# Sort keys from products with the centre column, and an earlier ranking, in a scanning kernel

## The chip, the core and the metric

The kernel runs on one core of one Trainium2 chip. The metric is device time in microseconds (us): the median over runs of the whole program.

## The reference, cut to what matters

Thirty-two images of 96 channels and 48x48 positions pass through two layers. The first mixes positions by a selective scan; its positions are sorted by their cosine similarity to the centre position before the scan, and put back afterwards. The second layer, a deformable convolution with its own feed-forward, is the kernel's pass two and is not touched here.

```python
x_conv = silu(dwconv2d(x_feat, conv2d_w, conv2d_b))
xf = x_conv.reshape(b, D, L)                                  # D = 96, L = 2304
xn = xf / maximum(norm(xf, axis=1), 1e-12)
cn = cf / maximum(norm(cf, axis=1), 1e-12)                    # cf: the centre position
sim = einsum('bdl,bd->bl', xn, cn)
sort_idx = argsort(-sim, axis=1); inv_idx = argsort(sort_idx, axis=1)
xseq = take_along_axis(xf, sort_idx)
...                                                           # dt, B, C from xseq; both directions
h = exp(dt * A) * h + (dt * x) * B;  y = sum(C * h)           # the scan, N = 16 states
y = take_along_axis(y, inv_idx)
out = layernorm(y) * gamma + beta + silu(batchnorm(dwconv2d(x_conv, local_w, local_b)))
```

## The kernel before, in words

**Laps and steps.** Pass one goes through the images in laps. A lap works at four images at once, one stage of each: E, the end of image i (gather of the scanned rows, norm over channels, turning back); S, the scan of image i+1; O, the ordering of image i+2 with its local convolution; N, norm, projection and convolution of image i+3. Twenty-nine laps are full, one by itself and 28 in a loop of two groups of 14; at both ends there are laps with some of the stages only. A lap has 72 steps, six rounds of twelve, and each engine's program runs through the steps in order, doing at each what the step lists. All engines issue in order, so the order of the text is the order of the work; semaphores between engines are counted.

**The scan's step.** PE replicates a row of B into PSUM (L750), DVE multiplies the drive in place (L1141, `drives`) and scans 128x768 elements (L1157), ACT has made the decay (L972), POOL multiplies the states by C (`hc`, L1383), and PE adds them up three steps later (L761). Beside that, at fixed steps, PE makes dt and bc from the sorted rows (`DT_AT`, `BC_AT`), ACT and POOL make the softplus and its parts (`mag` L1306, `rel` L1311, `one_e` L1316 on POOL, L911 to L926 on ACT), POOL splits B into a high and a low part (`rest`, L1320), which ACT's `lower` (L946) copies to bq, and SP spreads dt and dt*x over the partitions (L616, 12 transfers of each).

**The ordering (O).** In steps 0 to 5 PE turns the six chunks of 384 positions into rows (L825), ACT copies them to `rows` (L1017). In step 6 PE replicates the centre's row over the partitions (L831), ACT copies it beside the others as a nineteenth tile (L1022) and squares all (L1026); DVE sums the squares (L1206), ACT takes the root (L1029, with a change of its table and back), DVE inverts and multiplies the rows to unit length (L1209 to L1213), subtracts the centre's (L1215), ACT squares the differences (L1033), DVE sums them (L1220). The result `dist` orders the positions (step 14). From `O_REP` = 15 on PE and ACT replicate `dist` as columns of `sim`. From `O_CMP` = 26 on DVE compares one tile of 128 positions a step with all later positions (L1248, 2304 columns for tile 0 and 128 fewer for each tile), POOL settles ties within the tile (L1345, L1348), and PE counts the comparisons into ranks a step later (L853, L856). DVE takes the ranks in two parts, in steps 33 and 45 (`O_RANK`), as `rank_o` and a second copy `rank_s`; POOL scatters the rows to their sorted places, one tile a step in steps 34 to 39 and two a step in 46 to 51 (L1330). At step 57 SP loads them (`LOAD_ROWS`).

**The end (E).** From step 7 on POOL gathers the scanned rows by `rank_e`, two tiles a step (L1369), into `ended`, which lies in the memory of `cmp`. In step 17 DVE waits for the last gather, and copies `rank_s` to `rank_e` for the next lap (L1289); ACT squares what was gathered (L1062), DVE sums it in step 18 (L1265) and finishes the norm in step 20 (L1268); in steps 23 to 25 PE turns the result back. `NORM` = 46 and `CONV` = 52 are the first steps of N's norm and convolution.

## Time and profile before

| | us |
|---|---|
| median of three runs | 18420.75 |
| lowest and highest run | 18383.95, 18424.49 |
| the profiled execution, span of the trace | 17175.7 |
| one full lap of pass one in it (drive of step 0, 2142.16, to that of the next lap) | 306.98 |

| engine | busy us | share of the span |
|---|---|---|
| PE, TensorE matmul | 12732.8 | 74% |
| PEld, TensorE weight load (beside PE) | 6059.9 | 35% |
| DVE, VectorE | 14514.2 | 85% |
| ACT, ScalarE | 8968.6 | 52% |
| POOL, GpSimd | 12401.2 | 72% |

The profiled execution has no separate time; the span runs from the first to the last instruction that the profiler recorded, and the times of the runs are some 1245 us longer. The shares are means over two passes that have little in common. A line such as L1248 is a line of the kernel; an entry of a list in time has the start from the beginning of the span, the duration, the engine, the line, the operation, the output and the inputs with their shapes, and in square brackets the idle time of the engine before it and what ended that.

### The profile page before, as it was taken

To read this page: it belongs to the slowest core of one execution; us is meant where nothing else is said; L and a number is where in the kernel's file an instruction comes from. 1 tells how busy PE (TensorE), PEld (TensorE's weight loads), DVE (VectorE), ACT (ScalarE), POOL (GpSimd) and SP (SyncE) were. 2 spreads that over 40 slices of the span, in tenths; PEclk is the share of its full clock that TensorE was granted. 3 is DMA by queue.
4 is the path that set the end of the run, shared out by engine and by line. 5 is a ranking of instruction groups with operands and counts; after the bars stand their busy time and mean duration, and the time that the engine had idled before them with its cause. 6 is when DMAs were issued, how large, how long until landed. Compare 5 with 4: busy or idle time off the path is not lost. (4 is left out here: it accounts for less than half of the span.)

```text
span 17175.7 us, 183440 instructions
## 1 busy us (share of the span) xinstructions
PE 12732.8 (74%) x51055; PEld 6059.9 (35%) x51055; DVE 14514.2 (85%) x19220; ACT 8968.6 (52%) x16380; POOL 12401.2 (72%) x10756
## 2 busy tenths in 40 slices
PE   6777777777777777777787646777777777777776
PEld 3333333333333333333333312333333333333333
DVE  5888888888888888888888855988898989899998
ACT  4555655656556555565565534444444444444443
POOL 3777777777777777777777744777777777777776
PEclk9999998999999998999999867888888888888887
DMA  2333333333433333333433335666666666666665
GB/s 55 94 97 96 99 100 98 99 95 96 104 94 95 101 98 98 98 98 99 101 97 95 96 90 137 186 187 186 186 188 185 186 192 188 188 188 186 187 188 155
DMA packets 1297936, 2234.90 MB, mean 130 GB/s; under 512 B 713341, under 2 KB 759125, under 8 KB 1284629
## 3 DMA queue, kind: packets, MB, share of 16 engines
q1 hardware_dynamic: 896022, 1090.20, 25.1%
q0 software_dynamic: 368640, 1076.24, 22.3%
q10 hardware_dynamic: 32256, 56.64, 1.1%
q8 instruction: 425, 6.96, 0.2%
q14 instruction: 593, 4.86, 0.1%
HBM read 1493.27 MB, written 275.76 MB: 103 GB/s over the span
## 5 line engine op out<-in xcount | busy, mean ns | idle before, releaser
L1623 POOL DMA_INDIRECT G<-corners,idx x5184 | 4964.2, 958 | 1992.1 <-issue 1554.4
L1383 POOL TENSOR_TENSOR hc<-h,crep 128x768 f32<-128x768 f32 x2304 | 4176.4, 1815 | 2206.5 <-DVE h L1157 1233.9
L1141 DVE TENSOR_TENSOR ps<-dxr,ps 128x768 f32<-128x768 f32 x2304 | 2186.3, 949 | 1041.2 <-PE ps L750 1024.9
L1157 DVE TENSOR_TENSOR_SCAN h<-decay,carry,ps 128x768 f32<-128x768 f32 x1536 | 2776.4, 1808 | 145.5 <-ACT decay L972 85.3
L761 PE MATMUL ps<-hc,sel 128*96 128x512 f32 (+1 forms) x6144 | 2581.8, 548 | 353.4 <-POOL hc L1383 198.7
L972 ACT ACTIVATE decay<-dtr,a_neg 128x768 f32<-128x768 f32 x2304 | 2117.8, 926 | 348.2 <-DVE h L1157 332.8
L750 PE MATMUL ps<-bq,pick 128*128 128x512 bf16 (+1 forms) x4608 | 1233.8, 353 | 991.3 <-DVE h L1157 806.1
L1912 DVE TENSOR_TENSOR G<-G,ps 128x1152 f32<-128x1152 f32 (+1 forms) x1152 | 1724.7, 1497 | 0.0
L761 PEld LDWEIGHTS ps<-hc,sel 128*96 128x96 f32 x6144 | 1022.7, 182 | 1608.1 <-issue 1204.8
L1654 PE MATMUL ps<-cols_t,w_def 128*96 128x384 f32 x3456 | 1342.5, 550 | 178.3 <-ACT prow L1842 172.2
L869 PE MATMUL ps<-xcp,w_local 128*96 128x384 f32 x3456 | 1436.8, 538 | 40.7 <-POOL xcp L1357 39.2
L1925 DVE TENSOR_TENSOR ps<-ps,G 128x384 f32<-128x384 f32 (+1 forms) x2304 | 1407.4, 611 | 47.1
L1157 DVE TENSOR_TENSOR_SCAN h<-decay,ps 128x768 f32<-128x768 f32 x768 | 1342.2, 1748 | 32.3 <-ACT decay L972 2.5
L980 ACT ACTIVATE carry<-h 128x1 f32<-128x1 f32 x1536 | 303.0, 197 | 1934.4 <-DVE h L1157 1932.8
L810 PE MATMUL ps<-xnp,w_conv 128*96 128x384 f32 x3456 | 1292.6, 513 | 24.5 <-ACT x_in L1009 22.3
L1797 ACT ACTIVATE sq<-ps 96x384 f32<-96x384 f32 x576 | 280.1, 486 | 1944.1 <-PE ps L1661 1944.1
L1641 PE MATMUL ps<-ident,G 128*128 128x128 f32 x5184 | 1005.9, 311 | 94.2 <-DVE G L1927 93.1
L750 PEld LDWEIGHTS ps<-bq,pick 128*128 128x128 bf16 x4608 | 377.7, 101 | 1803.2 <-DVE h L1157 923.5
L1791 ACT ACTIVATE cols_t<-ps 128x512 f32<-128x512 f32 (+1 forms) x1728 | 832.8, 483 | 324.2 <-PE ps L1641 323.1
L1641 PEld LDWEIGHTS ps<-ident,G 128*128 128x128 f32 x5184 | 764.0, 162 | 466.6 <-issue 282.9
L1654 PEld LDWEIGHTS ps<-cols_t,w_def 128*96 128x96 f32 x3456 | 626.5, 187 | 831.3 <-issue 598.1
L1686 PE MATMUL ps<-hq,w2q 128*96 128x384 fp8e5 x1152 | 312.0, 389 | 773.8 <-ACT rs L1805 489.4
(243 smaller groups left out, 23803.3 us busy)
## 6 DMA issues: line engine op xcount, KB each, us to landing
crep<-c_rows SPq DMA_DIRECT2D x3072, 96.0 KB
dtr<-rel SPq DMA_DIRECT2D x2304, 96.0 KB, 2.2
dxr<-one_e SPq DMA_DIRECT2D x2304, 96.0 KB
corners<-prow SPq DMA_DIRECT2D x1536, 72.0 KB
G<-corners,idx POOLq DMA_INDIRECT x5184
x_in<-in_x SPq DMA_DIRECT2D x32, 864.0 KB, 6.6
local_all<-local_c ACTq DMA_DIRECT2D x192, 144.0 KB
sim<-sorted_rows SPq DMA_DIRECT2D x32, 864.0 KB, 6.8
```

The source lines that it names most:

```text
L750: m = pe.matmul(wide(bank_of("step", s), P)[:, a:b], Wt["pick"][:, ng, :], M["tall"]["bq"][:, q % 2, a:b], start=True, stop=True)
L761: m = pe.matmul(wide(BY, C)[:, a:b], Wt["sel"][:, cg, :], hc[:, v % HC, a:b], start=(v % ROUND == 0), stop=(v % ROUND == ROUND - 1))
L869: m = pe.matmul(ps[0:C, BV, 0:CH], Wt["w_local"][:, t, :], M["tall"]["xcp"][:, 8 * c + t // 3:8 * c + t // 3 + 8, t % 3:t % 3 + W], start= ...
L972: act.activation(decay[:, s % 3, :], dtr[:, q % 2, cg, :], ACT.Exp, scale=Wt["a_neg"][:, direction(q)[0], ng, cg:cg + 1]).then_inc(S["s_de ...
L1141: dve.tensor_tensor(drive, dxr[:, q % 2, cg, :], drive, ALU.mult).then_inc(S["s_drive"], 1)
L1157: dve.tensor_tensor_scan(along(h[:, v % HR, :], k), along(decay[:, v % 3, :], k), along(wide(bank_of("step", v % STEPS), P), k), first, AL ...
L1383: pool.tensor_tensor(hc[:, v % HC, :], h[:, v % HR, :], crep[:, g % CRING, :], ALU.mult).then_inc(S["s_weighted"], 1)
L1623: pool.indirect_dma_start(M["G"][:, slot(g), k, :], None, table(r), bass.IndirectOffsetOnAxis(M["idx"][side(r)][:, t, k:k + 1], 0)).then_i ...
L1641: m = pe.transpose(ps[:, BT + n % 2, (k % 4) * P:(k % 4 + 1) * P], M["G"][:, slot(t - 1), k, 0:P], ident[:])
L1654: m = pe.matmul(ps[0:C, BN, 0:CH], Wt["w_def"][:, k, :], M["cols"][:, of_e(w)[1] % 2, k, :], start=(k == 0), stop=(k == TAPS - 1))
L1912: dve.tensor_tensor(rows[:, :, 1:], rows[:, :, 1:], by[:, :, 1:].unsqueeze(3).to_broadcast([P, n, CORNERS - 1, C]), ALU.mult).then_inc(S[" ...
L1925: dve.tensor_tensor(acc[:, 0:n], acc[:, 0:n], rows[:, :, q], ALU.add).then_inc(S["p_half"], 1)
```

## The change

**Keys as products.** In steps 0 to 5 PE multiplies each tile of positions with the centre's column (`products`) and, one step later, the squares of the tile with a column of ones (`lengths`): one-column fp32 matmuls, 36 a lap. ACT makes the squares, 96x384 a step. At step 6 DVE takes the maximum with a floor, at 7 ACT makes the inverse root by Ln and Exp, at 8 DVE multiplies by three small operations on 128x18. The centre's row as a nineteenth tile, its replicate, both large squares, the root with its table, the multiply, the subtraction and both sums of rows leave the kernel.

**Steps.** `O_REP` goes from 15 to 9 and `O_CMP` from 26 to 19. With that `O_RANK` goes from 33 and 45 to 26 and 38, and the scatters from 34 to 39 and 46 to 51 (two a step) to 32 to 37 and 39 to 50, one a step. `NORM` and `CONV` keep their 46 and 52. ACT's `lower` comes seven steps after its bc instead of five.

**Ranks and memory.** The ranks lie in two buffers, taken by the parity of the lap, so DVE's copies `rank_s` and `rank_e` go, and its wait for the gather in step 17 with them; the wait stands ahead of the first ranks in step 26. `ended` lies in `unit`, the squares of E in the memory of `cmp`, and the waits follow.

```diff
-O_REP = O_DIST + 9
-O_CMP = 26
+O_REP = O_DIST + 3
+O_CMP = 19
-O_SCATTER = {**{O_RANK[0] + 1 + i: (i,) for i in range(6)},
-             **{O_RANK[1] + 1 + i: (6 + 2 * i, 7 + 2 * i) for i in range(6)}}
+O_SCATTER = {**{O_RANK[0] + 6 + i: (i,) for i in range(6)},
+             **{O_RANK[1] + 1 + i: (6 + i,) for i in range(12)}}
...
-    srows = unit[:, 0:NT, :]
+    srows = ended = unit
-    ended = M["cmp"][:].rearrange("p a l -> p (a l)").bitcast(F32)[:, 0:NT * C].rearrange("p (t c) -> p t c", c=C)
+    e_squares = M["cmp"][:].rearrange("p a l -> p (a l)").bitcast(F32)[:, 0:NT * C].rearrange("p (t c) -> p t c", c=C)
+    x_squares = sim[0:C, :]
+    products, lengths, inv_x, sq_x = (ps[:, BS, CH + 32 * i:CH + 32 * i + NT] for i in range(4))
+    rank = lambda: M["rank"][:, (parity + lap[0]) % 2]
...
+            def square_lengths(c):
+                pe.wait_ge(S["o_square"], past("o_square") + c + 1)
+                for t in range(TPC * c, TPC * (c + 1)):
+                    m = pe.matmul(lengths[:, t:t + 1], x_squares[:, t * P:(t + 1) * P], Wt["ones"][0:C, 0:1], start=True,
+                                  stop=True)
+                return m
...
+                    for t in range(TPC * s, TPC * (s + 1)):
+                        pe.matmul(products[:, t:t + 1], x[:, t * P:(t + 1) * P], x[:, CENTRE:CENTRE + 1], start=True,
+                                  stop=True)
+                    if s >= 1:
+                        square_lengths(s - 1)
...
-                    pe.matmul(ps[:, BS, 0:C], x[:, CENTRE:CENTRE + 1].to_broadcast([C, P]), ident[0:C, 0:C], start=True,
-                              stop=True).then_inc(S["o_centre"], 1)
+                    square_lengths(NCH - 1).then_inc(S["o_products"], 1)
...
+                    act.activation(x_squares[:, chunk(s)], x[:, chunk(s)], ACT.Square).then_inc(S["o_square"], 1)
...
-                    act.activation(unit[:], rows[:], ACT.Square).then_inc(S["o_rowsq"], 1)
-                if s == O_DIST + 3:
                     act.wait_ge(S["o_len"], past("o_len") + 1)
-                    act.activation(M["rlen"][:], M["rlen"][:], ACT.Sqrt).then_inc(S["o_root"], 1)
-                    act.preload_act_table_set("natural_log_exp_and_others")
-                if s == O_DIST + 6:
-                    act.wait_ge(S["o_diff"], past("o_diff") + 1)
-                    act.activation(unit[:, 0:NT, :], unit[:, 0:NT, :], ACT.Square).then_inc(S["o_diffsq"], 1)
+                    step(act.activation(M["root_x"][:], M["rlen"][:], ACT.Ln))
+                    step(act.activation(inv_x, M["root_x"][:], ACT.Exp, scale=-0.5))
+                    act.activation(sq_x, inv_x, ACT.Square).then_inc(S["o_inv"], 1)
...
-                    if O:
-                        act.wait_ge(S["o_dist"], past("o_dist") + 1)
-                    act.activation(unit[:, 0:NT, :], ended, ACT.Square).then_inc(S["e_sq"], 1)
+                    if lap[0]:
+                        act.wait_ge(S["o_ranked"], past("o_ranked"))
+                    act.activation(e_squares, ended[:], ACT.Square).then_inc(S["e_sq"], 1)
...
-                if s - 5 in bc_at:
-                    lower(bc_at[s - 5])
+                if s - 7 in bc_at:
+                    lower(bc_at[s - 7])
...
-                    dve.tensor_reduce(rlen[:], unit[:], AX.X, ALU.add).then_inc(S["o_len"], 1)
...
-                    step(dve.tensor_tensor(unit[:], rows[:], across(length), ALU.mult))
-                if s == O_DIST + 5:
-                    dve.tensor_tensor(unit[:, 0:NT, :], unit[:, 0:NT, :],
-                                      unit[:, CEN_TILE:CEN_TILE + 1, :].to_broadcast([P, NT, C]),
-                                      ALU.subtract).then_inc(S["o_diff"], 1)
...
-                    step(dve.tensor_reduce(apart, unit[:, 0:NT, :], AX.X, ALU.add))
...
+                    dve.tensor_scalar(rlen[:], lengths, 1e-24, None, ALU.max).then_inc(S["o_len"], 1)
+                    step(dve.tensor_tensor(root_x[:], rlen[:], sq_x, ALU.mult))
+                    step(dve.scalar_tensor_tensor(out=root_x[:], in0=root_x[:], scalar=-3.0, in1=inv_x,
+                                                  op0=ALU.add, op1=ALU.mult))
+                    dve.tensor_tensor(dist[:], root_x[:], products, ALU.mult).then_inc(S["o_dist"], 1)
...
+                    if j == 0 and E:
+                        dve.wait_ge(S["e_gather"], past("e_gather") + 16 * NT)
...
-                    step(dve.tensor_tensor(M["rank_o"][:, tiles], ps[:, BS, tiles], M["not_after"][:, tiles],
-                                           ALU.subtract))
-                    dve.tensor_copy(M["rank_s"][:, tiles], M["rank_o"][:, tiles]).then_inc(S["o_rank"], 1)
+                    dve.tensor_tensor(rank()[:, tiles], ps[:, BS, tiles], M["not_after"][:, tiles],
+                                      ALU.subtract).then_inc(S["o_rank"], 1)
...
-                if Sc and s == E_NORM:
-                    if E:
-                        dve.wait_ge(S["e_gather"], past("e_gather") + 16 * NT)
...
-                    dve.tensor_copy(M["rank_e"][:], M["rank_s"][:]).then_inc(S["r_kept"], 1)
...
-                            pool.wait_ge(S["o_ranked"], past("o_ranked"))
-                            pool.wait_ge(S["r_kept"], past("r_kept"))
+                            pool.wait_ge(S["e_back"], past("e_back"))
```

## Rows read from the trace of the kernel before

**Rows 1.** The page: span, and busy time, share and instructions of each engine.

```profile
span 17175.7 us, 183440 instructions
...
PE 12732.8 (74%) x51055; PEld 6059.9 (35%) x51055; DVE 14514.2 (85%) x19220; ACT 8968.6 (52%) x16380; POOL 12401.2 (72%) x10756
```

**Rows 2.** Stretches of one lap: length, busy (instructions) PE, PEld, DVE, ACT, POOL; PEclk, DMA, GB/s.

```profile
2142.16:2164.06 21.90, 19.96 (x92) 10.11 (x91) 18.56 (x17) 14.56 (x27) 10.89 (x6) 1.00 0.37 101
2164.06:2223.08 59.02, 44.86 (x141) 20.82 (x140) 51.76 (x44) 32.11 (x50) 51.81 (x36) 0.91 0.46 111
2223.08:2272.26 49.18, 38.39 (x203) 19.55 (x201) 45.28 (x38) 29.38 (x56) 29.89 (x22) 1.00 0.38 100
2272.26:2319.68 47.42, 32.73 (x171) 15.29 (x170) 44.73 (x48) 17.50 (x25) 41.56 (x40) 0.79 0.36 92
2319.68:2350.06 30.38, 20.27 (x69) 8.39 (x68) 21.31 (x26) 11.55 (x20) 24.20 (x20) 0.81 0.44 108
...
2372.55:2449.14 76.59, 64.71 (x292) 30.32 (x293) 61.51 (x58) 58.89 (x82) 53.83 (x37) 1.00 0.43 103
```

**Rows 3.** List in time, PE and its loads: start, duration, operation, shapes, idle before.

```profile
2155.77 1.42 PEld L719 LDWEIGHTS ps<-centring,y 96*128 96x128 f32 x12 [0.65 <-issue]
...
2160.79 0.50 PE L750 MATMUL ps<-bq,pick 128*128 128x512 bf16 x2 [0.74 <-ACT unit L956]
...
2257.52 0.56 PE L856 MATMUL ps<-one,cmp 128*128 128x1 bf16 x17
```

**Rows 4.** List in time, DVE, steps 11 to 18.

```profile
2182.95 3.89 DVE L1215 TENSOR_TENSOR unit<-unit 128x1728 f32<-128x1728 f32 x1
...
2216.54 0.35 DVE L1289 COPY rank_e<-rank_s 128x18 int32<-128x18 int32 x1 [4.52 <-DMA cmp<-scan_rows,rank_e]
2216.92 1.81 DVE L1157 TENSOR_TENSOR_SCAN h<-decay,carry,ps 128x768 f32<-128x768 f32 x1
...
2219.50 1.94 DVE L1265 TENSOR_REDUCE var_y<-unit 128x18 f32<-128x1728 f32 x1
```

**Rows 5.** List in time, POOL, step 6.

```profile
2164.22 1.82 POOL L1383 TENSOR_TENSOR hc<-h,crep 128x768 f32<-128x768 f32 x1 [1.60 <-DVE h L1157]
```

**Rows 6.** Stretch of steps 6 to 18 in the last lap (no ordering); columns as above.

```profile
9906.25:9962.98 56.73, 34.77 (x86) 13.30 (x86) 39.43 (x33) 22.78 (x37) 49.58 (x36) 0.79 0.35 91
```

**Rows 7.** List in time, DVE, step 17 of the last lap.

```profile
9956.44 0.34 DVE L1289 COPY rank_e<-rank_s 128x18 int32<-128x18 int32 x1 [6.46 <-DMA cmp<-scan_rows,rank_e]
```

**Rows 8.** List in time, ACT, steps 17, 46 and 56.

```profile
2216.54 1.64 ACT L1062 ACTIVATE unit<-cmp 128x1728 f32<-128x1728 f32 x1 [3.42 <-DMA cmp<-scan_rows,rank_e]
...
2346.55 0.94 ACT L922 ACTIVATE one_e<-mag,ones 96x768 f32<-96x768 f32 x1 [2.19 <-DMA dxr<-one_e]
...
2388.25 0.84 ACT L946 ACTIVATE bq<-rest 32x768 bf16<-32x768 f32 x1 [3.52 <-POOL rest L1320]
```

**Rows 9.** List in time, DVE, steps 26 and 43: comparisons and a drive.

```profile
2249.90 0.96 DVE L1141 TENSOR_TENSOR ps<-dxr,ps 128x768 f32<-128x768 f32 x1 [1.06 <-PE ps L750]
2250.77 2.61 DVE L1248 TENSOR_SCALAR_CACHE_REDUCE cmp<-sim,dist 128x2304 bf16<-128x2304 f32 x1
...
2331.59 0.34 DVE L1248 TENSOR_SCALAR_CACHE_REDUCE cmp<-sim,dist 128x128 bf16<-128x128 f32 x1
```

**Rows 10.** List in time, POOL, steps 30 to 42.

```profile
2272.42 1.81 POOL L1383 TENSOR_TENSOR hc<-h,crep 128x768 f32<-128x768 f32 x1 [1.76 <-DVE h L1157]
...
2287.96 1.81 POOL L1383 TENSOR_TENSOR hc<-h,crep 128x768 f32<-128x768 f32 x1
...
2294.69 1.81 POOL L1383 TENSOR_TENSOR hc<-h,crep 128x768 f32<-128x768 f32 x1 [0.92 <-DVE h L1157]
...
2298.90 1.82 POOL L1383 TENSOR_TENSOR hc<-h,crep 128x768 f32<-128x768 f32 x1
...
2327.05 1.80 POOL L1311 TENSOR_TENSOR rel<-rel,mag 96x768 f32<-96x768 f32 x1
```

**Rows 11.** List in time, SP's queue, step 41: the first spread.

```profile
2328.88 7.72 SPq L616 DMA_DIRECT2D dtr<-rel  x12
```

More of the change, by code:

```diff
@@ L549, in pass_one @@
     each = dict.fromkeys(["n_ctr", "n_sq", "n_var", "n_inv", "n_xn", "n_conv", "n_silu", "n_pad", "o_turned", "o_rep",
-                          "o_sim", "o_lconv", "o_local", "o_stats"], NCH)
-    each.update(dict.fromkeys(["o_centre", "o_rowsq", "o_len", "o_root", "o_diff", "o_diffsq", "o_dist",
-                               "e_sq", "e_var", "e_root", "e_inv", "r_kept"], 1))
+                          "o_sim", "o_lconv", "o_local", "o_stats", "o_rows", "o_square"], NCH)
+    each.update(dict.fromkeys(["o_products", "o_len", "o_inv", "o_dist", "e_sq", "e_var", "e_root", "e_inv"], 1))
     each.update(dict.fromkeys(["o_cmp", "o_tie", "o_same", "o_ranked"], NT))
@@ L668, in _ @@
                         sp.wait_ge(S["o_turned"], past("o_turned") + NCH)
-                        sp.wait_ge(S["o_centre"], past("o_centre") + 1)
+                        sp.wait_ge(S["o_products"], past("o_products") + 1)
                     if i:
@@ L950, in rows_of @@
                 act.wait_ge(S["s_yturned"], past("s_yturned") + i + 1)
-                if O and not (E and i == 0):
-                    act.wait_ge(S["o_dist"], past("o_dist") + 1)
+                if E:
+                    act.wait_ge(S["e_back"], past("e_back") + (NSC if i else 0))
                 at = wide(bank_of("back", i), P, 1024)
@@ L1013, in order @@
                 if s < NCH:
+                    if s == 0 and lap[0]:
+                        act.wait_ge(S["n_silu"], past("n_silu"))
+                        act.wait_ge(S["s_turned"], past("s_turned"))
+                        act.wait_ge(S["o_scatter"], past("o_scatter"))
+                    act.activation(x_squares[:, chunk(s)], x[:, chunk(s)], ACT.Square).then_inc(S["o_square"], 1)
                     act.wait_ge(S["o_turned"], past("o_turned") + s + 1)
-                    if s == 0 and lap[0]:
-                        act.wait_ge(S["o_scatter"], past("o_scatter"))
                     act.activation(rows[:, TPC * s:TPC * (s + 1), :],
@@ L1200, in order @@
             def order(s):
-                rlen, flag, dist = M["rlen"], M["flag"], M["dist"]
-                length, apart = ps[:, BS, CH:CH + NT + 1], ps[:, BS, CH + P // 2:CH + P // 2 + NT]
-                across = lambda ap: ap.unsqueeze(2).to_broadcast([P, ap.shape[1], C])
+                rlen, root_x, dist = M["rlen"], M["root_x"], M["dist"]
+                if s == O_DIST:
+                    dve.wait_ge(S["o_products"], past("o_products") + 1)
+                    dve.tensor_scalar(rlen[:], lengths, 1e-24, None, ALU.max).then_inc(S["o_len"], 1)
@@ L1204, in order @@
                 if s == O_DIST + 2:
-                    dve.wait_ge(S["o_rowsq"], past("o_rowsq") + 1)
-                    dve.tensor_reduce(rlen[:], unit[:], AX.X, ALU.add).then_inc(S["o_len"], 1)
-                if s == O_DIST + 4:
-                    dve.wait_ge(S["o_root"], past("o_root") + 1)
-                    step(dve.tensor_scalar(length, rlen[:], 1e-12, None, ALU.max))
-                    dve.tensor_scalar(flag[:], length, 1e-12, None, ALU.is_le)
-                    step(dve.reciprocal(length, length))
-                    step(dve.tensor_tensor(unit[:], rows[:], across(length), ALU.mult))
@@ L1214, in order @@
-                if s == O_DIST + 5:
-                    dve.tensor_tensor(unit[:, 0:NT, :], unit[:, 0:NT, :],
-                                      unit[:, CEN_TILE:CEN_TILE + 1, :].to_broadcast([P, NT, C]),
-                                      ALU.subtract).then_inc(S["o_diff"], 1)
-                if s == O_DIST + 7:
-                    dve.wait_ge(S["o_diffsq"], past("o_diffsq") + 1)
-                    step(dve.tensor_reduce(apart, unit[:, 0:NT, :], AX.X, ALU.add))
-                if s == O_DIST + 8:
-                    step(dve.tensor_tensor(apart, apart, flag[:, 0:NT], ALU.add))
-                    step(dve.tensor_scalar(flag[:, CEN_TILE:], flag[:, CEN_TILE:], -1.0, 1.0, ALU.mult, ALU.add))
-                    dve.tensor_scalar(dist[:], apart, flag[:, CEN_TILE:], None, ALU.mult).then_inc(S["o_dist"], 1)
+                    dve.wait_ge(S["o_inv"], past("o_inv") + 1)
@@ L1243, in order @@
                         if E:
-                            dve.wait_ge(S["e_back"], past("e_back") + NSC)
+                            dve.wait_ge(S["e_var"], past("e_var") + 1)
                     if t >= 2:
@@ L1264, in end @@
                     dve.wait_ge(S["e_sq"], past("e_sq") + 1)
-                    dve.tensor_reduce(var_y[:], unit[:, 0:NT, :], AX.X, ALU.add).then_inc(S["e_var"], 1)
+                    dve.tensor_reduce(var_y[:], e_squares, AX.X, ALU.add).then_inc(S["e_var"], 1)
                 if n == 3:
```

51 lines of the change are left out of this document (21 added, 30 removed).

## Prediction, made before the changed kernel ran

> **What bounds the kernel now.** I read the page first, then pass one image by image. The page says that no engine is full: VectorE (DVE) 85%, GpSimd (POOL) 72%, TensorE (PE) 74% [rows 1]. That average hides stages with different limits, so the view that counts is the busy time of each engine in stretches of one lap, cut at the starts of the `drives` of steps 0, 6, 19, 30, 40 and 53, with steps 47 to 52 left out [rows 2]. The reader is to look in each row for the engine nearest to the length: in steps 0 to 5 PE (19.96 of 21.90 us), in 6 to 18 POOL and DVE level (51.81 and 51.76 of 59.02), in 19 to 29 DVE (45.28 of 49.18), in 30 to 39 DVE and POOL (44.73 and 41.56 of 47.42), in 40 to 46 none (POOL 24.20 of 30.38), in 53 to 71 PE (64.71 of 76.59). The lap is 306.98 us, and 29 of these full laps make up most of pass one; pass two isn't touched. Then I read each engine's list in time for what stands at the end of its waits.
>
> **The change, stretch by stretch.** A PE pass is one weight load with its matmul. An fp32 product is two of them.
>
> *Steps 0 to 5.* Each of six chunks gets three `products` and, a step later, three `lengths`: 6 fp32 matmuls with one column, 12 passes a step in steps 1 to 5. The nearest row has the same stationary shape, 96x128 fp32: 12 loads in 1.42 us, 0.118 a pass [rows 3], so 1.42 us a step. PE runs without a break here; one gap of 0.74 us behind ACT [rows 3] takes some of it in step 4. Step 1's share is hidden; steps 2 to 4 pay 1.42, 1.1 and 0.5: **+3.0**. From below, the rank matmuls, 17 with one bf16 column each, took 0.56 us, 0.033 a pass [rows 3]: then the cost is about +0.5. From above, load and product one after the other, 0.118 + 0.033 a pass, give 1.8 a step and +4.2. I take 0.118: it is the row with the same operand. The six squares on ACT add some 2.7 to 14.56 us of 21.90 [rows 2] and fit.
>
> The Trainium skill ("TensorE: Matmul & The Clock Gate", section "Back-to-back issue gap") lists an isolated matmul of 1 to 64 columns at its issue floor of about 25 ns, which by itself would make the six products of a step a matter of 0.3 us and this term about +0.5. Its section "LDWEIGHTS (loading the stationary operand)" says that loading takes the columns over 1.2, about 107 ns for 128 columns; the load row agrees (0.118), the rank row doesn't (0.033). The first rule would give rival B's time, the second the forecast's.
>
> *Steps 6 to 18.* The change takes most here: a multiply, two sums of rows and a subtraction that took 3.89 us beside POOL [rows 4], and ACT's two squares and two table loads. DVE's wait of 4.52 us in step 17 for the last gather [rows 4] moves to step 18, behind ACT's square. But POOL works without a break from 2164.22 until that gather [rows 5], whatever DVE does. The trace holds the trial: the last lap has no ordering, DVE is busy 39.43 us in these steps, and they still take 56.73 [rows 6]; there DVE waits 6.46 for the same gather [rows 7]. The gather lands 52.4 us after step 6 begins (2216.54 - 2164.06 [rows 2, 4]), in the last lap 50.2 after (9956.44 - 9906.25 [rows 6, 7]). Behind the landing come ACT's square, 1.64 [rows 8], DVE's sum of rows, 1.94, and a scan, 1.81 [rows 4]: 50.2 + 5.3 = 55.5, small overlaps taken off. **-3.5** (bounds 0, if POOL's list is all that counts, and -8, if the gather comes forward with DVE).
>
> *Steps 19 to 29.* The comparisons start seven steps earlier. Tile 0 took 2.61 us, the last 0.34 [rows 9]: 0.133 less for each tile. Tiles 0 to 3 are here now, 0 to 10 afterwards; with all shifted, tiles 4 to 10 come in, 7 x 2.53 - 0.133 x 49 = 11.2 net of the overlap. DVE had waits here, up to 1.06 us in four steps that had no comparison, for the replicate on PE [rows 9], some 3.5 together; the comparisons can hide in them. All hidden gives +7, none +10.5 (with 0.7 saved elsewhere). I take **+8.0**, nearer to hidden, since in the steps that have a comparison now the drive waits for nothing.
>
> *Steps 30 to 39.* DVE loses tiles 4 to 13 and gets 11 to 17: 44.73 falls to about 35. Nothing of that comes out directly, because POOL has 41.56 here. From hc of step 29 at 2272.42 to hc of step 32 at 2287.96 POOL has softplus, ties and hc end to end [rows 10]: 15.54, unchanged. Then four steps with a tie and a scatter at 4.21 each (2294.69 to 2298.90 [rows 10]): 32.4 at hc of step 36. From there three steps remain, each a drive of 0.96 [rows 9] and a scan of 1.81 [rows 4], with bc's eviction on ACT (about 0.8, like bq's [rows 8]) and the remainder on DVE (about 0.95, like a drive) between them: estimated at 10.1, together 42.6, **-4.8** (bounds -1, if ties and scatters are as dense as now, and -9, DVE's own reduction).
>
> *Steps 40 to 46.* Seven scatters come in, four comparisons and ties go out. DVE is freed for nothing: the chain runs POOL rel at 2327.05 [rows 10], SP's 12 dtr spreads, 7.72 us [rows 11], then 12 dxr, and ACT's one_e waits for their landing at 2346.55 [rows 8]. Up to rel's end POOL has two hc, mag, a scatter and rel: estimated at 8.5 from the 1.80 of each. From rel's end (2328.85) to the drive of step 47 it takes 21.2 now; with one tie less ahead of hc and no comparison, 20.8: 29.3, **-1.1** (bounds -4 and 0). Queue by queue: on POOL, scatters in steps 39 to 50 stand ahead of hc and softplus, on SP nothing is moved past but the load of x, which waits for `o_products` at step 9, long done.
>
> *Steps 47 to 52.* Scatters thin out on POOL, and nothing else changes there: **0**.
>
> *Steps 53 to 71.* ACT's `lower` is moved two steps back. It waited 3.52 us for POOL's rest at 2388.25 [rows 8] and held up the unit copies and the convolution behind it. **-1.5** (bounds 0, if PE is full anyway, and -2.2).
>
> The two buffers of ranks, the smaller `rows` and the first gather's wait on e_back cost nothing: what they wait for is dozens of steps old. The wait that the change adds, DVE's rank at step 26 on the gather, comes nine steps after that gather's landing.
>
> The sum per lap: 3.0 - 3.5 + 8.0 - 4.8 - 1.1 + 0 - 1.5 = +0.1, times 29 = +3. At the ends the lap that has only ordering and norm loses its chain of row passes, once: five of 1.64 to 1.94 us by the rows of that size [rows 4, 8], about -8. Together -5. The profiled execution's span is 17175.7 us [rows 1], the median of the runs 18420.75, 1245 above; I leave that difference as it is. **Forecast: 18,415 us**, no change that a measurement can tell (some 0.2%, or 37 us). Its own range is 18,370 to 18,460.
>
> **The rivals.**
> **B, the products are cheap.** A pass at 0.033 instead of 0.118, as in the rank row. Then 2.5 us less per lap, 72 in all: 18,345. It decides below 0.06 us a pass. For it speaks that moving one column needs no array time; against it that the load row has the same shape of operand.
> **C, the comparisons collide with the end of the image before: slower.** In steps 19 to 28 PE also has e's normalise and transposes back (steps 23 to 25), the convolution and order's rank matmuls, and ACT the ends' copies. If PE's and ACT's work between two drives exceeds DVE's 4.4 to 5.2 us, the waits for the replicate stay whole beside the comparisons: +10.5 instead of +8.0, and root_y's two operations don't shorten, 0.9 more: +3.4 a lap, 99 us in all, 18,515. It decides from that point on; PE's 38.39 of 49.18 [rows 2] say that it is near.
> **D, DVE bounds the lap everywhere.** Some 11.5 us of removed passes and the 4.5 of the wait come out whole, 16 a lap, 464 in all: 17,955. Against it stands the last lap [rows 6].
> **That the change doesn't do what it says:** the wait on the gather doesn't vanish, it moves from step 17 on DVE to ACT's square, and DVE waits for that; this is in the sum.
>
> **How the numbers follow.** Forecast 0.36 (its range on both sides of 18,415: 0.06 faster, 0.27 same, 0.03 slower), B 0.27 (0.01 of it same), C 0.30 (0.03 same), D 0.07. Faster: 0.06 + 0.26 + 0.07 = 0.39; same 0.31; slower 0.03 + 0.27 = 0.30. The 8-in-10 range takes B with its own spread at one end, where the gather coming forward and -9 in steps 30 to 39 add to it, and C at the other with the dearer products: 18,260 to 18,560; D lies outside.
>
> **What the profile after would show.** Lap by stretch: 24.9, 55.5, 57.2, 42.6, 29.3, 22.5 and 75.1 us. In steps 2 to 4 the replicate waits behind loads of 0.118 us (B: about 0.03). POOL still goes without a break to the last gather, which lands some 50 us after step 6 begins, and ACT's square stands at the end of that wait. In 19 to 29 the drives wait for nothing (C: still 0.6 to 1.1 us each). In 40 to 46 ACT's one_e waits for dxr, and DVE behind it. The prediction is wrong if steps 6 to 18 follow DVE, that is, if they fall below 50 us, or if 30 to 39 stay at 47.

## The result, and the profile after

The changed kernel takes 18,499.17 us (median), the kernel before 18,421.98 on the same chip: a ratio of 1.0048, 95% interval 1.0037 to 1.0059. The forecast was 18,415 and no change; it is slower by some 80 us, outside the forecast's own range (18,370 to 18,460), inside the 8-in-10 range, on the side of rival C. The kernel before had medians from 18,276 to 18,422 us on the chips of the later comparisons, so from here on kernels are compared by their ratio to it on the same chip. The profiled execution of the kernel before is no measure for the span: of the 1325 us between 17175.7 and 18501.1, 1228 lie behind the last drive, in pass two, which is the same code (at a granted clock of 0.79 there and 0.72 here). The 1245 us between its span and the median were thus a shorter execution, and not time outside the span: the changed kernel's profiled execution took 18502.86 us, 1.8 more than its span. Pass one, from the first to the last drive, takes 9865.4 us before and 9967.8 after, at granted clocks of 0.90 and 0.91.

The page after, its span and engines (columns as in [rows 1]):

```profile
span 18501.1 us, 187079 instructions
...
PE 13294.4 (72%) x52729; PEld 6521.8 (35%) x53295; DVE 14128.6 (76%) x18932; ACT 8932.7 (48%) x16476; POOL 12374.1 (67%) x10756
```

One lap after, cut at the same steps as [rows 2], with steps 47 to 52 as a row of their own:

```profile
1839.39:1864.26 24.87, 24.71 (x147) 16.60 (x149) 18.65 (x17) 16.08 (x32) 11.17 (x7) 1.00 0.29 79
1864.26:1921.00 56.74, 42.94 (x148) 21.08 (x150) 40.70 (x36) 28.42 (x53) 50.09 (x37) 0.92 0.46 117
1921.00:1979.61 58.61, 45.08 (x268) 22.91 (x272) 55.62 (x53) 28.68 (x53) 37.01 (x36) 0.88 0.31 82
1979.61:2022.20 42.59, 29.85 (x110) 13.06 (x112) 34.42 (x42) 17.16 (x23) 39.04 (x34) 0.91 0.37 97
2022.20:2052.05 29.85, 17.86 (x52) 7.04 (x51) 19.96 (x16) 12.27 (x21) 27.21 (x18) 0.94 0.49 129
2052.05:2073.93 21.88, 16.05 (x43) 6.47 (x46) 20.79 (x23) 14.17 (x27) 19.79 (x14) 0.77 0.22 60
2073.93:2150.00 76.07, 65.31 (x294) 31.64 (x299) 61.52 (x59) 59.82 (x85) 47.68 (x31) 0.98 0.39 98
```

DVE has lost 11 us in steps 6 to 18 (51.76 to 40.70), and the stretch 2.3. Over 28 laps (all but the two outermost on each side), from the starts of the drives:

| steps | before, mean us | after, mean us | change | forecast |
|---|---|---|---|---|
| 0 to 5 | 22.5 | 25.7 | +3.2 | +3.0 |
| 6 to 18 | 59.1 | 56.7 | -2.3 | -3.5 |
| 19 to 29 | 49.2 | 58.6 | +9.4 | +8.0 |
| 30 to 39 | 47.8 | 42.7 | -5.1 | -4.8 |
| 40 to 46 | 30.1 | 30.0 | -0.1 | -1.1 |
| 47 to 52 | 22.6 | 21.9 | -0.7 | 0 |
| 53 to 71 | 78.3 | 77.2 | -1.1 | -1.5 |
| lap | 309.7 | 312.9 | +3.2 | +0.1 |

DVE after, list in time: the waits in steps 6 and 18, ahead of the drives of steps 23 to 26 and 33, and in step 46:

```profile
1866.11 0.18 DVE L1212 TENSOR_SCALAR rlen<-ps 128x18 f32<-128x18 f32 x1 [0.89 <-PE ps L822]
...
1916.97 1.95 DVE L1258 TENSOR_REDUCE var_y<-cmp 128x18 f32<-128x1728 f32 x1 [6.42 <-ACT cmp L1070]
...
1944.44 0.96 DVE L1149 TENSOR_TENSOR ps<-dxr,ps 128x768 f32<-128x768 f32 x1 [0.59 <-PE ps L752]
...
1949.86 0.96 DVE L1149 TENSOR_TENSOR ps<-dxr,ps 128x768 f32<-128x768 f32 x1 [0.74 <-PE ps L752]
...
1955.37 0.96 DVE L1149 TENSOR_TENSOR ps<-dxr,ps 128x768 f32<-128x768 f32 x1 [0.96 <-PE ps L752]
...
1960.89 0.96 DVE L1149 TENSOR_TENSOR ps<-dxr,ps 128x768 f32<-128x768 f32 x1 [0.66 <-PE ps L752]
...
1994.43 0.96 DVE L1149 TENSOR_TENSOR ps<-dxr,ps 128x768 f32<-128x768 f32 x1 [3.78 <-PE ps L752]
...
2048.56 1.48 DVE L1128 SCALAR_TENSOR_TENSOR mag<-one_e,mag 96x768 f32<-96x768 f32 x1 [5.49 <-ACT one_e L936]
```

The wait of 4.52 us in step 17 [rows 4] is now 6.42 in step 18, behind ACT's square, which starts when the last gather has landed:

```profile
1915.29 1.64 ACT L1070 ACTIVATE cmp<-unit 128x1728 f32<-128x1728 f32 x1 [6.40 <-DMA unit<-scan_rows,rank]
```

PE after, products and lengths of one step, a replicate and a count:

```profile
1840.81 0.73 PE L835 MATMUL ps<-x_in 96*128 96x1 f32 x6
1841.40 0.81 PE L822 MATMUL ps<-ones,sim 96*128 96x1 f32 x6
...
1943.90 0.50 PE L752 MATMUL ps<-bq,pick 128*128 128x512 bf16 x2 [2.46 <-DVE h L1165]
...
1990.85 0.16 PE L867 MATMUL ps<-one,tie 128*128 128x1 bf16 x1 [2.95 <-POOL tie L1334]
```

The twelve passes take from 1840.81 to 1842.07, where the next group starts: 0.105 us each. The replicate of step 23 starts when the scan of step 22 ends, not earlier.

Step 1 has two lengths. In 24 of the 28 laps it takes 3.4 to 4.5 us, in four 7.0 to 8.4, with the same work but PE at a lower granted clock; in the kernel before no lap has it over 4.5. On average that is 4.16 against 3.75, 0.4 of the +3.2 in steps 0 to 5. In the experiments the number of such long laps changes, so it is given where it matters.

### The profile page after: what moved, and what is told of

The parts are those of the page before. It is cut to its first block and busy times, and to the rows that moved or that the text cites. A ratio compares the mean times of both kernels' runs of the same rounds, so it can differ in the third digit from the quotient of the medians.

```text
span 18501.1 us, 187079 instructions
## 1 busy us (share of the span) xinstructions
PE 13294.4 (72%) x52729; PEld 6521.8 (35%) x53295; DVE 14128.6 (76%) x18932; ACT 8932.7 (48%) x16476; POOL 12374.1 (67%) x10756
## 3 DMA queue, kind: packets, MB, share of 16 engines
q1 hardware_dynamic: 896022, 1090.20, 22.6%
## 5 line engine op out<-in xcount | busy, mean ns | idle before, releaser
L763 PE MATMUL ps<-hc,sel 128*96 128x512 f32 (+1 forms) x6144 | 2485.3, 530 | 587.0 <-POOL hc L1368 477.0
L1639 PE MATMUL ps<-cols_t,w_def 128*96 128x384 f32 x3456 | 1443.9, 583 | 353.6 <-ACT prow L1827 328.0
L752 PE MATMUL ps<-bq,pick 128*128 128x256 bf16 (+1 forms) x4042 | 1080.3, 339 | 774.9 <-DVE h L1165 591.7
L763 PEld LDWEIGHTS ps<-hc,sel 128*96 128x96 f32 x6144 | 982.7, 175 | 1835.3 <-issue 1076.3
L883 PE MATMUL ps<-xcp,w_local 128*96 128x384 f32 x3456 | 1494.6, 555 | 145.1 <-ACT local_c L1054 122.5
L1626 PE MATMUL ps<-ident,G 128*128 128x128 f32 x5184 | 1051.8, 323 | 107.4 <-DVE G L1912 38.8
L1626 PEld LDWEIGHTS ps<-ident,G 128*128 128x128 f32 x5184 | 817.9, 170 | 529.0 <-issue 415.8
L1741 PE MATMUL ps<-sel_off,offc 96*128 96x27 f32 x1152 | 278.5, 391 | 840.9 <-ACT offc L1837 832.3
```

Source lines behind the costliest of these rows:

```text
L752: m = pe.matmul(wide(bank_of("step", s), P)[:, a:b], Wt["pick"][:, ng, :], M["tall"]["bq"][:, q % 2, a:b], start=True, stop=True)
L763: m = pe.matmul(wide(BY, C)[:, a:b], Wt["sel"][:, cg, :], hc[:, v % HC, a:b], start=(v % ROUND == 0), stop=(v % ROUND == ROUND - 1))
L883: m = pe.matmul(ps[0:C, BV, 0:CH], Wt["w_local"][:, t, :], M["tall"]["xcp"][:, 8 * c + t // 3:8 * c + t // 3 + 8, t % 3:t % 3 + W], start= ...
L1626: m = pe.transpose(ps[:, BT + n % 2, (k % 4) * P:(k % 4 + 1) * P], M["G"][:, slot(t - 1), k, 0:P], ident[:])
L1639: m = pe.matmul(ps[0:C, BN, 0:CH], Wt["w_def"][:, k, :], M["cols"][:, of_e(w)[1] % 2, k, :], start=(k == 0), stop=(k == TAPS - 1))
```

## The experiments

Each kernel is the changed one with the edit shown, unless another is named.

**The move undone.** The keys, buffers and `lower` stay.

```diff
-O_REP = O_DIST + 3
-O_CMP = 19
+O_REP = O_DIST + 9
+O_CMP = 26
...                                          # O_SCATTER as in the kernel before
```

> The changed kernel with O_REP, O_CMP and the scatters back at the steps of the kernel before (15, 26, one a step from 34 and two a step from 46); the products, the buffers of ranks and lower at seven steps stay. Theory 1, the move is what costs: the lap (312.9 us changed) gives back the 9.4 us of steps 19 to 29 and loses the 5.1 of steps 30 to 39 and some 0.6 behind them, 309.2 a lap, 107 us less in all: 18,392, at or a little under the kernel before. Theory 2, the products in steps 0 to 5 are what costs and the move gives something: the time stays at 18,499 or rises by up to 100.

Ratio 1.0073 (1.0061 to 1.0085): slower still. Steps 6 to 18, 19 to 29, 30 to 39 and 40 to 46 of one lap:

```profile
1867.31:1924.19 56.88, 43.72 (x145) 21.00 (x144) 40.60 (x36) 28.29 (x53) 50.19 (x37) 0.89 0.46 117
1924.19:1975.03 50.84, 42.41 (x204) 21.66 (x203) 43.88 (x38) 28.84 (x53) 29.20 (x22) 0.92 0.35 95
1975.03:2022.29 47.26, 31.08 (x171) 14.83 (x170) 44.60 (x48) 17.62 (x25) 41.57 (x40) 0.88 0.33 90
2022.29:2052.74 30.45, 18.88 (x69) 8.15 (x68) 21.21 (x24) 11.66 (x20) 24.20 (x20) 0.89 0.44 110
```

Theory 1 fell: the loss is there without the move. Steps 0 to 5 take 26.9 on average, 4.4 more than before: 2.9 in steps 2 to 5, beside the products, and 1.4 in step 1, which is long in 11 of 28 laps. Of DVE's 11 us in steps 6 to 18 only 2.2 come out; then the end of the image, which hangs on the gather, runs into steps 19 to 24, 1.5 longer than before. By the two ratios the move by itself gives 0.25% back; the profiled laps don't show it (312.7 us without the move, 312.9 with it), so how much of the 0.25% is the move and how much step 1 is not shown.

**The comparison ahead of the drive.**

```diff
+                if O and O_CMP <= s < O_CMP + NT:
+                    order(s)
+                if Sc:
                     drives(s)
...
-                    order(s)
+                    if not O_CMP <= s < O_CMP + NT:
+                        order(s)
```

> The changed kernel with DVE's comparison of a step ahead of that step's drive instead of behind it; nothing else is moved. Theory 1, the PSUM area: replicates, the turned-back result, dt and bc take two areas in turn, so a replicate that follows one of the others waits for the scan of the step just before, and the drive waits for the replicate; a comparison behind the drive covers none of that, a comparison ahead of it covers all. The four waits of the drives in steps 23 to 26 (0.59, 0.74, 0.96, 0.66, together 2.95 us a lap) go: 86 us in all, 18,413. Theory 2, rival C as it was put (PE and ACT have more work between two drives than DVE): the waits stay, the time is within 20 us of 18,499.

Ratio 0.9999 (0.9989 to 1.0009), 0.49% under the changed kernel: theory 1's size. DVE, the comparison ahead of step 23's drive and the drives of steps 23 and 24, and steps 19 to 29 as a stretch:

```profile
1923.27 2.06 DVE L1241 TENSOR_SCALAR_CACHE_REDUCE cmp<-sim,dist 128x1792 bf16<-128x1792 f32 x1
...
1925.24 0.96 DVE L1149 TENSOR_TENSOR ps<-dxr,ps 128x768 f32<-128x768 f32 x1
...
1929.87 0.96 DVE L1149 TENSOR_TENSOR ps<-dxr,ps 128x768 f32<-128x768 f32 x1
```

```profile
1903.30:1957.62 54.32, 43.03 (x273) 21.94 (x272) 53.65 (x55) 28.14 (x50) 35.13 (x36) 0.94 0.34 89
```

The drives of steps 19 to 29 wait for nothing; DVE is busy 53.65 of 54.32. Steps 22 to 25, at whose ends the four waits stood, take 18.6 us instead of 21.8 on the average of 28 laps. (Tile 0 counts into step 18 here, so of the 4.3 us that the stretch loses some 2 are a shift of the cut; steps 30 to 39 lose 1.0, and the whole lap is 3.1 shorter, 309.7.)

**Products twice.** Both loops issue each matmul two times.

> The changed kernel with every products and lengths matmul issued twice. Theory 1, a pass costs its weight load on a PE that is full in steps 0 to 5: 12 more passes a step at the 0.105 us that the changed trace shows, 1.26 us in five steps and 0.6 in step 6, less what gaps are left: 6 us a lap, 180 in all, 18,680. Theory 2, rival B: 0.033 a pass, 2 us a lap, 18,557. Theory 3, PE has room: 18,499.

Ratio 1.0302 (1.0289 to 1.0316), more than any theory. One step's PE, and steps 0 to 5:

```profile
1954.80 1.40 PE L837 MATMUL ps<-x_in 96*128 96x1 f32 x12
1956.06 1.48 PE L823 MATMUL ps<-ones,sim 96*128 96x1 f32 x12
```

```profile
1937.22:1972.12 34.90, 34.90 (x210) 24.85 (x209) 18.64 (x16) 16.73 (x32) 14.10 (x8) 0.90 0.22 59
```

24 passes take 2.60 us (1954.80 to 1957.40), 0.108 each: the price of theory 1, for steps 2 to 4 of this lap are each 1.33 to 1.38 us longer. The rest comes in steps 1, 5 and 6 (3.0, 3.0 and 3.9 longer), in which the granted clock is at half speed for part of the time (3.4, 3.2 and 6.8 us of this lap, none in the lap shown of the changed kernel).

**DT_AT's fifth entry 47 instead of 45.**

> The changed kernel with the fifth entry of DT_AT at 47 instead of 45, so that its softplus and its spread come two steps later. Theory 1: in step 46 DVE waits 5.5 us for ACT's one_e, which waits until SP has spread the dxr of the round before; two steps later that spread is done, and nothing else waits: steps 40 to 46 fall from 29.9 to 24.5 us, 160 in all, 18,340. Theory 2: the spread of the fifth round then comes late for step 60, or the work lands in steps that are full, and the gain is given back there: within 40 us of 18,499.

Ratio 1.0068 (1.0056 to 1.0081): theory 2, and worse. On the average of 28 laps step 46 falls from 10.07 to 4.37 us and step 44 from 5.68 to 3.20, while step 45 rises from 3.47 to 7.44. So steps 40 to 46 are 4.2 us shorter (25.8), most of theory 1's 5.4. Steps 47 to 71 give 3.0 of that back, and steps 0 and 1 another 2.6, since step 1 is long in 20 of 28 laps. The drive at the end of step 45, and steps 0 and 1 of one lap:

```profile
2043.04 0.96 DVE L1149 TENSOR_TENSOR ps<-dxr,ps 128x768 f32<-128x768 f32 x1 [4.10 <-issue]
```

```profile
1834.55:1837.89 3.34, 3.34 (x9) 1.50 (x8) 2.70 (x3) 1.11 (x3) 2.23 (x2) 0.50 0.80 248
1837.89:1844.90 7.01, 7.01 (x27) 4.60 (x30) 2.72 (x3) 1.82 (x5) 3.20 (x2) 0.64 0.18 49
```

POOL goes through hc and one scatter a step from 2022 to 2051 in the changed kernel with no gap over 0.2 us (27.21 of 29.85 us busy), and PE, in order, holds the replicate behind the sum that waits for hc (2.90 and 3.75 us in the edited kernel). Part of DVE's wait moved to another step, and what makes this kernel slower than the changed one is step 1: without steps 0 and 1 its lap is 1.1 us shorter.

**Scatters at 27 to 32** (`O_RANK[0] + 1 + i`).

> The changed kernel with the first six scatters in steps 27 to 32, right behind their ranks, instead of 32 to 37. Theory 1: POOL's list is what bounds steps 30 to 39 (39.0 of 42.6 us busy), and it has room in steps 19 to 29 (37.0 of 58.6); five scatters of 1.2 us with their gaps leave the stretch, so it falls by 4 to 6 us and steps 19 to 29 keep their 58.6: 115 to 175 us in all, ratio to the kernel before 0.995 to 0.998. Theory 2: the scatters delay the ties and hc in steps 27 to 31, which are followed by DVE, and the time moves there: ratio 1.003 to 1.007, as the changed kernel.

Ratio 1.0152 (1.0138 to 1.0165): both theories missed. Steps 19 to 29 keep 58.6, steps 30 to 39 rise from 42.7 to 46.9. POOL's room lies in steps 19 to 26; behind the first ranks it has softplus, ties and hc, and the scatters put these back until step 33. Of the 6.0 us that the lap loses 1.6 are steps 0 and 1, with step 1 long in 11 of 28 laps.

**Three gathers a step** (`GATHERS = 3`).

> The changed kernel with three gathers a step in steps 7 to 12 instead of two in steps 7 to 15; the number is the same. Theory 1: the last gather lands when POOL's own list reaches it; three hc of 1.8 us now stand behind it instead of ahead, so it lands 5.4 us earlier (some 45.6 us after step 6 begins instead of 51), and DVE's wait of 6.4 us in step 18 falls to 1 to 2; steps 6 to 18 fall from 56.7 to 52 or 53, since hc's delay can hold up the scan in between: 110 to 140 us in all, ratio to the kernel before 0.997 to 0.999. Theory 2: the whole of POOL's work up to step 18 binds, not the place of the gather in it; what is saved at the gather is lost at hc, and the ratio stays within 0.001 of 1.0048.

Ratio 1.0112 (1.0096 to 1.0128). DVE, steps 12, 14 and 18:

```profile
1897.53 0.96 DVE L1149 TENSOR_TENSOR ps<-dxr,ps 128x768 f32<-128x768 f32 x1 [4.11 <-PE ps L752]
...
1909.44 0.96 DVE L1149 TENSOR_TENSOR ps<-dxr,ps 128x768 f32<-128x768 f32 x1 [3.67 <-PE ps L752]
...
1927.79 1.94 DVE L1258 TENSOR_REDUCE var_y<-cmp 128x18 f32<-128x1728 f32 x1
```

The wait for the gather is gone, and the same time stands in front of hc (PE's sum waits 3.09 us for it ahead of step 12's drive): steps 6 to 18 take 57.2 against 56.7. It is POOL's whole list that binds there, as theory 2 has it, though the ratio is outside its forecast. Of the 4.3 us that the lap loses, 2.6 are steps 0 and 1 (step 1 is long in 18 of 28 laps) and 1.1 steps 30 to 39.

**The local convolution from step 6** (`LOCAL = 6`).

> The changed kernel with LOCAL at 6 instead of 0: the local convolution's 30 steps of matmuls run in steps 6 to 40. Theory 1: PE is full in steps 0 to 5 (24.71 of 24.87 us), where the products stand beside the local convolution; without its five pairs of taps (1.46 us each) the stretch falls from 25.7 to 20 us, DVE's own length, while in steps 36 to 40 PE has room: 5 us a lap, 150 in all, ratio to the kernel before 0.996 to 0.998. Theory 2: the place of the products is not what binds; ratio 1.003 to 1.007, as the changed kernel.

Ratio 1.0042 (1.0028 to 1.0055), as the changed kernel. Steps 0 to 5 give 1.9 us, not 5, and steps 30 to 39 take 2.2 back. PE is still the nearest to full in steps 0 to 5 (22.05 of 23.03 us in one lap), with less work, but at a granted clock of 0.87 instead of 1.00:

```profile
1842.80:1865.83 23.03, 22.05 (x129) 16.06 (x133) 18.65 (x17) 15.95 (x32) 11.10 (x7) 0.87 0.27 78
```

**Ties of tiles 11 to 17 on DVE.**

```diff
+                    if t >= T_DVE:                   # T_DVE = 11
+                        dve.wait_ge(S["o_tie"], past("o_tie") + t)
+                        dve.scalar_tensor_tensor(out=M["tie"][:, t % 2, :], in0=sim[:, t * P:(t + 1) * P],
+                                                 scalar=dist[:, t:t + 1], in1=Wt["before"][:],
+                                                 op0=ALU.is_equal, op1=ALU.mult).then_inc(S["o_tie"], 1)
```

> The changed kernel with the ties of tiles 11 to 17 (steps 30 to 36) on DVE, as one operation on 128x128 behind that tile's comparison, instead of two on POOL. Theory 1: in steps 30 to 39 POOL's list binds (39.0 of 42.6 us), and what DVE waits for there is PE, which waits in order for POOL's tie (2.95 us ahead of the count in step 31) with the replicate behind it; POOL loses 7 x 1.05 us, DVE gets some 0.3 each, the stretch falls to about 38: 4 to 5 us a lap, 130 in all, ratio to the kernel before 0.997 to 0.999. Theory 2: hc and the scatters hold the stretch at its length without the ties, or DVE's own wait on the order of the ties costs as much: ratio 1.003 to 1.006.

**rel and one_e of three rounds on DVE.**

```diff
+                q = dt_at.get(s - 5)
+                if q in Q_DVE:                       # Q_DVE = (1, 3, 4)
...
+                    dve.tensor_tensor(rel[:], rel[:], mag[:], ALU.add).then_inc(S["s_sum"], 1)
+                q = dt_at.get(s - 6)
+                if q in Q_DVE:
...
+                    dve.tensor_tensor(one_e[:], rel[:], xs[:, span(q)], ALU.mult).then_inc(S["s_dtx"], 1)
```

> The changed kernel with rel and one_e of the rounds at 2, 26 and 36 of DT_AT on DVE, one step later than they stand on POOL. Theory 1: POOL's list binds steps 6 to 18 up to the gather's landing and steps 30 to 46; it loses 3.6 us for each round, DVE gets 1.9. The gather lands some 3.6 us earlier, steps 6 to 18 fall from 56.7 to about 53, steps 30 to 46 from 72.7 to about 68: 7 to 8 us a lap, 220 in all, ratio to the kernel before 0.992 to 0.995. Theory 2: POOL's mag comes late, DVE waits for it with the drive behind it, and what POOL gains DVE loses: ratio 1.003 or more.

**All three together, and two of them.**

> The comparison ahead of the drive, the seven ties and the three rounds of rel and one_e on DVE, in one kernel. If the three bind at different places their gains add up, 3.2 + 4 + 7 less what overlaps in steps 30 to 39: 11 to 13 us a lap, 320 to 380 in all, ratio to the kernel before 0.984 to 0.988. If DVE becomes the bound where it takes over, half of that: 0.992.

> The changed kernel with the comparison ahead of the drive, and the three rounds of rel and one_e on DVE; the ties stay on POOL. Theory 1: the two cut at different places, the waits behind the scan in steps 23 to 26 and POOL's list in steps 6 to 18 and 30 to 46, and what went wrong with all three together came from the ties on DVE ahead of the drive: 3.4 and 3.2 us a lap, ratio to the kernel before 0.990 to 0.993. Theory 2: the order ahead of the drive and a relieved POOL don't go together in steps 29 to 36, where the kernel with all three had PE at half its clock for 19 of 48.7 us: ratio 0.996 or more.

Ties on DVE: 1.0033 (1.0022 to 1.0043), theory 2; the stretch keeps its 42.8. rel and one_e on DVE: 0.9958 (0.9945 to 0.9972), half of the forecast gain: 1.5 us in steps 6 to 18, 4.3 in 30 to 46, and 2.0 lost in steps 0 and 1. All three: 1.0116 (1.0097 to 1.0134), so both forecasts missed; without the ties, 0.9980 (0.9970 to 0.9990), theory 2's ratio. There, however, 6.3 of theory 1's 6.6 us a lap come out in steps 6 to 71, and steps 0 and 1 take 2.0 back, with step 1 long in 15 of 28 laps. A tie on DVE in the first and in the third of these kernels, and steps 30 to 39 of the third:

```profile
1970.09 0.34 DVE L1248 SCALAR_TENSOR_TENSOR tie<-sim,dist,before 128x128 bf16<-128x128 f32 x1
```

```profile
2023.35 1.89 DVE L1249 SCALAR_TENSOR_TENSOR tie<-sim,dist,before 128x128 bf16<-128x128 f32 x1
```

```profile
1993.72:2042.50 48.78, 31.24 (x102) 13.40 (x103) 45.86 (x48) 17.25 (x24) 27.18 (x18) 0.78 0.34 89
```

In the first kernel the operation takes 0.33 to 1.45 us, in the third, where it stands ahead of the drive and starts while POOL's hc runs in every full lap, 1.08 to 1.89; and DVE, relieved by the change, is the nearest to full again in steps 30 to 39 (45.86 of 48.78).

**The kernel before with rel and one_e on DVE.**

> The kernel before with the same three rounds of rel and one_e on DVE, one step later than on POOL; nothing of the change is in it. Theory 1, the prediction's reading of steps 6 to 18: POOL's list binds them in the kernel before too, so that the landing comes 1.5 to 3 us earlier although DVE gets 1.9 to 4 us more work there, and steps 30 to 46 fall by 3 to 4: 3 to 6 us a lap, ratio 0.990 to 0.995. Theory 2, rival D's reading: DVE binds (51.8 of 59.0 and 44.7 of 47.4 us), and 3 x 1.9 to 4 us more on DVE make it slower: ratio 1.01 to 1.03.

Ratio 1.0023 (1.0014 to 1.0032), between the theories. Steps 6 to 18 and 30 to 39, and DVE's copy in step 17:

```profile
1858.02:1917.48 59.46, 45.61 (x146) 21.61 (x145) 55.65 (x47) 32.11 (x50) 49.61 (x34) 0.91 0.45 110
1966.77:2019.53 52.76, 33.58 (x172) 15.59 (x171) 49.39 (x51) 17.62 (x25) 39.60 (x38) 0.79 0.30 78
```

```profile
1910.62 0.67 DVE L1299 COPY rank_e<-rank_s 128x18 int32<-128x18 int32 x1 [0.40 <-DMA cmp<-scan_rows,rank_e]
```

In steps 6 to 18 of the kernel before, DVE takes 4 us more and makes them only 0.4 longer (rival D would have made it 4): they came out of the wait for the gather, 0.40 us instead of 4.52. But POOL's 2 us less don't shorten them either; that the two lists are coupled through hc would explain it and is not shown. In steps 30 to 39 DVE does bind: +5.0.

**PE kept busy.** Matmuls that nobody reads, ahead of the wait: in steps 17 and 18 of the changed kernel; and in steps 69 to 71 of the kernel with the comparison ahead and rel and one_e on DVE.

```diff
+                    if O:
+                        for _ in range(FILL.get(s, 0)):
+                            pe.matmul(ps[:, BS, CH:CH + P], ident[:], ident[:], start=True, stop=True)
```

> The changed kernel with matmuls that nobody reads (128 columns, into a part of PSUM that is free then), 5 in step 17 and 15 in step 18, where PE stands idle while DVE and ACT wait for the gather. Without them the granted clock falls to 0.50 there (1912 to 1920 us in the lap read) and is at 0.5 for 14.2 us of steps 19 to 29, against 4.0 in the kernel before. Theory 1, the PSUM area: the waits of 0.59 to 0.96 in steps 23 to 26 are the replicate behind the scan, at either level of the clock; they fall to 0.59 each at most, steps 19 to 29 from 58.6 to 58, ratio to the kernel before 1.003 to 1.006. Theory 2, the clock: PE at half speed makes the waits; they go, 2.9 us a lap, ratio 1.000 to 1.002.

> The kernel with the comparison ahead of the drive and rel and one_e on DVE, plus 12 matmuls that nobody reads in steps 69 to 71, where PE has gaps of 0.7 to 1.9 us. Step 1 takes 7.0 us in that kernel and 3.5 in the kernel before, with the same work ahead of it but the granted clock at 0.5. Theory 1, the clock falls because PE idles in steps 69 to 71: it stays at 1.00, step 1 falls to 3.5 and step 0 to 2.7, 4 us a lap, 120 in all, ratio to the kernel before 0.990 to 0.993. Theory 2: step 1 is held by something else (POOL's pad, ACT), or the clock falls anyway: ratio 0.997 to 1.001.

Steps 17 and 18: 1.0030 (1.0020 to 1.0041). The clock stays at 1.00 through the wait and is at 0.94 over steps 19 to 29, against 0.88; these steps take 58.6 as before the edit, and the drives' four waits are still there:

```profile
1947.50 0.96 DVE L1153 TENSOR_TENSOR ps<-dxr,ps 128x768 f32<-128x768 f32 x1 [0.92 <-PE ps L753]
1952.92 0.96 DVE L1153 TENSOR_TENSOR ps<-dxr,ps 128x768 f32<-128x768 f32 x1 [0.74 <-PE ps L753]
1958.13 0.96 DVE L1153 TENSOR_TENSOR ps<-dxr,ps 128x768 f32<-128x768 f32 x1 [0.66 <-PE ps L753]
1963.66 0.96 DVE L1153 TENSOR_TENSOR ps<-dxr,ps 128x768 f32<-128x768 f32 x1 [0.66 <-PE ps L753]
```

Theory 1: what is over in steps 19 to 29 is the order of the areas, not the clock. In front of each of these four drives PE's replicate has itself waited for the scan just before it (0.78 to 3.78 us). In the changed kernel's lap that held for three of the four; ahead of step 25's replicate PE had work without a break, part of it at half clock.

Steps 69 to 71: 0.9912 (0.9899 to 0.9926), theory 1, and the fastest kernel here, ahead of the kernel before and the changed one; step 1 is long in 2 of 28 laps. Steps 0 and 1 of one lap without the matmuls; then the last 4.5 us ahead of step 0, and steps 0 and 1, with them:

```profile
1811.65:1814.99 3.34, 3.34 (x9) 1.50 (x8) 2.69 (x3) 1.11 (x3) 2.23 (x2) 0.50 0.79 246
1814.99:1821.99 7.00, 7.00 (x27) 4.59 (x30) 2.71 (x2) 1.81 (x5) 3.20 (x2) 0.64 0.20 54
```

```profile
1801.00:1805.52 4.52, 3.27 (x27) 2.19 (x22) 4.40 (x4) 4.16 (x6) 2.26 (x2) 1.00 0.63 164
1805.52:1808.22 2.70, 2.70 (x19) 1.92 (x17) 2.61 (x4) 0.09 (x1) 1.81 (x1) 1.00 0.93 260
1808.22:1811.67 3.45, 3.45 (x17) 1.66 (x20) 2.69 (x4) 2.35 (x6) 2.40 (x2) 1.00 0.45 129
```

## Why the prediction was wrong

The step that failed is the overlap in steps 19 to 29: the comparisons were to hide most of the drives' waits, and they hid almost none. Most mechanisms of the sum held; but it stood near zero, and three of its terms (steps 6 to 18, 19 to 29 and 40 to 46) were 1.0 to 1.4 us a lap too low. The lap comes out at +3.2 instead of +0.1, in the profiled executions some 90 us over 29 laps; the medians differ by 77.

- **Steps 0 to 5, right.** 0.105 us a pass against the 0.118 taken from [rows 3]; +3.2 against +3.0, of which +2.9 in steps 2 to 5, beside the products, and +0.4 in step 1, for which the sum has no term. Rival B fell, in the trace and with the products issued twice.
- **Steps 6 to 18, right mechanism, too much gain.** -2.3 against -3.5. The landing comes 51.0 us after step 6 begins (1915.29, when ACT's square starts, less 1864.26), not 50.2. DVE's first wait in step 6 for the lengths (0.89) puts back the scan, and POOL's list stands 0.59 us for it; and step 19's drive waits 0.36. The last lap, from which the 50.2 was taken, has no products. That another place of the gather doesn't help was shown by three gathers a step.
- **Steps 19 to 29, the step that failed.** +9.4 against +8.0. The prediction let the comparisons hide most of the 3.5 us of waits, "since in the steps that have a comparison now the drive waits for nothing". That was misread: in steps 27 to 35 of the lap that it read the drives wait for nothing, but in steps 36 and 38, where dt and bc come between two replicates, they waited in the kernel before too, with a comparison in the step ahead:

```profile
2299.25 0.96 DVE L1141 TENSOR_TENSOR ps<-dxr,ps 128x768 f32<-128x768 f32 x1 [0.74 <-PE ps L750]
...
2310.00 0.96 DVE L1141 TENSOR_TENSOR ps<-dxr,ps 128x768 f32<-128x768 f32 x1 [0.98 <-PE ps L750]
```

  `wait_free` gives replicates, turned-back results, dt and bc two PSUM areas in turn, so in steps 23 to 26 the replicate needs the area of the scan just before it; a comparison that ends ahead of this scan covers nothing. 2.95 of the 3.5 us stayed. The comparison ahead of the drive takes them away, and a full clock doesn't.
- **Rival C** had the price (18,515) and its sign, 0.59 to 0.96 us ahead of four drives, but not the mechanism: by its point of decision, PE's work between two drives, the order on DVE would not have mattered.
- **Steps 30 to 39, right number** (-5.1 against -4.8). That POOL's list binds them is only partly borne out: it gave 1.8 us when rel and one_e left POOL and nothing when the ties did, and in the kernel before more work on DVE made them 5.0 longer.
- **Steps 40 to 46, right chain, too much gain.** -0.1 against -1.1. Up to the end of POOL's rel (2030.77) it takes 8.6 us in the lap shown, estimated at 8.5, and from there to the drive of step 47 21.3, estimated at 20.8; the other 0.3 is the lap from which the sum started, 30.38 against 30.1 on average. That the wait for dxr is what binds was mostly borne out: with it out of step 46 the stretch fell by 4.2 us, though hc, behind one scatter a step, took part of it back.
- **Steps 47 to 71** gave 1.8 together against 1.5; `lower` took 0.8 us out of step 56. **The ends**: the first drive starts at 269.2 instead of 274.5, 5 us earlier where the sum has 8; and the last two laps, which have only some of the stages, are 11.1 us longer together, for which it has no term.
- **Rival D** fell: 11 us less of DVE work gave 2.3 in steps 6 to 18.

The clock is not what made the kernel slower as a whole: in pass one PE's granted clock is 0.91 after and 0.90 before. Its share by way of step 1 is 0.4 us a lap in the profiled execution; what it is in the others, and why a lap gets the one or the other length after edits far from it, stays open.

## What to carry to other kernels

Ask of each wait which instruction of the waiting engine itself it follows: work placed ahead of that instruction covers none of it, the same work behind it covers all. Before calling a wait hidden, look for a place in the old trace where the same two things already meet; here steps 36 and 38 were one. Where two engines' lists end together, work taken from one comes out only as far as the other's slack, and moving the wait isn't removing it. A sum of terms with opposite signs needs an own range for each term, and a forecast of no change with errors of 1 us in 300 is a coin toss.
